# A decoder in three stages on one tile: centring split from 1/sqrt(var) in the norms, biases carried forward, fold and fillers placed anew

**Profile.** One profiled execution on the slowest core, in us unless ns is written; L12 is line 12 of the kernel. 1 busy time (PEld: TensorE's weight loads), 2 busy tenths in 40 slices (PEclk: granted clock), 3 DMA queues, 4 the chain that ended last, 5 costly groups with the idle time before them and its releaser, 6 DMA issues.

```text
span 309.3 us, 4751 instructions; the slowest of 8 cores (308.0 to 309.3 us)
## 1 busy us (share of the span) xinstructions
PE 267.5 (86%) x1673; PEld 172.6 (56%) x1673; DVE 169.9 (55%) x491; ACT 179.7 (58%) x455; POOL 109.5 (35%) x181
## 2 busy tenths in 40 slices
PE   2998887989889888897999799979987998899886
PEld 1564553666657644344754575466456645754574
DVE  2424434334343335697369737873885388449743
ACT  1334533467666631269556946794588558756862
POOL 1212313223222110395029404920591069008800
PEclk9999999999999999899999999999999999999999
DMA  6999980031343000000022004100500050000000
GB/s 132 297 323 266 311 313 6 2 115 37 123 152 122 2 0 1 0 2 0 1 89 120 1 2 142 64 2 1 205 4 1 0 207 3 2 1 0 0 3 8
DMA packets 4634, 23.66 MB, mean 77 GB/s; under 512 B 897, under 2 KB 1793, under 8 KB 3073
## 3 DMA queue, kind: packets, MB, share of 16 engines
q1 hardware_dynamic: 4610, 23.36, 23.2%
HBM read 23.29 MB, written 0.07 MB: 76 GB/s over the span
## 4 chain that ended last, share of the span: by engine, by line
PE 42%; POOL 21%; ACT 15%; DVE 12%; issue 8%; DMA 1%; SPq 0%; POOLq 0%; DVEq 0%; ACTq 0%
PE ps L244 9%; PE ps L449 6%; POOL inv L960 6%; POOL wf L981 5%; PE ps L305 3%; ACT cc L612 3%; ACT dd L612 3%; PE ps L275 2%; PE ps L310 2%; PE ps L413 2%; POOL wf L985 2%; PE ps L238 2%; POOL ln_r L912 2%; ACT L654 2%; POOL inv L970 2%
## 5 line engine op out<-in xcount | busy, mean ns | idle before, releaser
L244 PE MATMUL ps<-ident_h 128*128 128x512 bf16 x240 | 69.1, 399 | 2.4 <-ACT cc L612 2.2
L912 POOL TENSOR_TENSOR ln_r<-mv,minus_half 128x1 f32<-128x1 f32 x25 | 13.7, 548 | 122.8 <-DVE mv L673 122.8
L960 POOL TENSOR_TENSOR inv<-ss,minus_half 128x4 f32<-128x4 f32 x42 | 42.1, 1019 | 1.0
L244 PEld LDWEIGHTS ps<-ident_h 128*128 128x128 bf16 x240 | 22.0, 103 | 22.4 <-issue 4.1
L449 PE MATMUL ps<-pt,w 128*128 128x128 f32 x192 | 25.1, 279 | 0.0
L404 PE MATMUL ps<-wvo,xs 128*128 128x512 f32 x48 | 23.6, 593 | 0.0
L449 PEld LDWEIGHTS ps<-pt,w 128*128 128x128 f32 x192 | 23.2, 191 | 0.2
L825 DVE TENSOR_TENSOR wf<-ps,tabs 128x512 f32<-128x512 f32 x36 | 23.0, 681 | 0.0
L705 DVE TENSOR_TENSOR yy<-act,ps 128x128 f32<-128x128 f32 x16 | 4.6, 287 | 30.6 <-ACT act L550 21.1
L394 PE MATMUL ps<-w,xs 128*128 128x512 f32 x36 | 19.6, 627 | 2.0 <-DVE wf L814 2.0
L847 DVE TENSOR_REDUCE mx<-ps 128x2 f32<-128x256 f32 x48 | 18.0, 418 | 4.9 <-PE ps L435 4.1
(11 more groups left out here) (193 smaller groups left out, 577.0 us busy)
## 6 DMA issues: line engine op xcount, KB each, us to landing
w<-in_w_dram SPq DMA_DIRECT2D x6, 1557.0 KB, 9.1
wf<-in_wf_dram SPq DMA_DIRECT2D x6, 1024.0 KB, 5.6
w<-in_w_dram SPq DMA_DIRECT2D x7, 768.0 KB, 14.7
w<-in_w_dram SPq DMA_DIRECT2D x1, 576.0 KB, 7.0
qks<-in_qk_scale_dram SPq DMA_DIRECT2D x1, 384.0 KB, 22.1
cst<-in_consts_dram SPq DMA_DIRECT2D x1, 320.0 KB, 7.4
w<-in_w_dram SPq DMA_DIRECT2D x1, 192.0 KB, 4.5
tok<-in_x_dram SPq DMA_DIRECT2D x1, 64.0 KB, 1.7
```

Source lines behind the costliest of these rows:

```text
L244: pe.matmul(ps[bank][:, :].rearrange("p (h t) -> p h t", h=4), ident_h[:, :], ident_h[:, :].unsqueeze(1).to_broadcast([128, 4, 128]), star ...
L912: pool.tensor_tensor(ln_r[:, :], mv[:, 1:2], minus_half[:, :], ALU.pow).then_inc(sem("ln_rstd"), 1)
L960: pool.tensor_tensor(inv3[t][:, h], ss3[t][:, h], minus_half[:, :].to_broadcast([128, 4]), ALU.pow)\
```

**Starting point.**

| What | Value |
|---|---|
| Time, median of 3 runs | 311.56 us |
| The profiled execution: its time, its span | 311.06 us, 309.3 us |
| Busy: PE, DVE, ACT, POOL | 267.5, 169.9, 179.7, 109.5 us |
| The chain that ended last: PE, POOL, ACT, DVE, issue | 42, 21, 15, 12, 8% |
| Fillers | 240 matmuls, 69.1 us; one takes 376 ns at the least, 379 median, 634 at the most |
| Granted clock of TensorE (PEclk) | 9 in every slice of the span but one, which has 8; 1.00 over the blocks |
| Block 0 and block 7, first key matmul to the attention's gelu | 7.88 to 13.29 us, 98.21 to 102.25 us |
| Stage 1, stage 2, stage 3 | to about 110.3, to 128.4, to the end |

**Computes.**

```python
# 1: eight blocks of a linear attention and an FFN, on y = ln(x)
for i in range(8):
    Q, K, v = elu(y@Wq+bq)+1, elu(y@Wk+bk)+1, y@Wv+bv
    V = Q * sum_s(K*v) / (Q * sum_s(K) + 1e-6)
    y = ln(gelu(V@Wo + bo) + y, ln1_s, ln1_b)
    y = ln(gelu(gelu(y@W1 + b1)@W2 + b2) + y, ln2_s, ln2_b)
x = x + y
# 2: cross attention of ln(x) to a context, 4 heads, gated decays, then a norm by heads
x = x + headnorm(decay_attention(ln(x), ctx, ctx))
# 3: z = ln(x); six layers with a window of 32 keys, 16 heads of 64
for i in range(6):
    z = local_attention(shift(z)@Wqkv) @ Wo + z
    u = ln(shift(z), g, b)
    a, gate = split(u@W1 + b1)
    z = (a * gelu(gate))@W2 + b2 + z
x = x + z
```

**Change tried.** The pass that subtracts the mean (`centred`) no longer waits for 1/sqrt(var). PE transposes the centred tile (`turned`), DVE multiplies it by the scale of each feature (`scaled`), and PE spreads 1/sqrt(var) over all partitions by a transpose of the broadcast column (`spread`); DVE multiplies the two (`normed`). In the layers the mean is spread the same way and subtracted from the tile that already lies feature by token. The norm's bias is left out there and added to what follows: W1'b to the FFN's bias, Wv'b, Wk'b and Wq'b to the next block's biases, b itself to the residual through `norm_rows`, each product by a small matmul and a small DVE sum. The fold has one unit in each of blocks 2 to 6, three in block 7 and four in stage 2. Fillers of the blocks and of the layers' norms are mostly removed. The DMA of block 1's weights moves ahead of the constants. ScalarE's copies of the turned tile in stage 2 go to DVE. The diff is cut to its core.

```diff
-FILL_V0, FILL_V, FILL_O, FILL_LN = 2, 4, 1, 7
-FILL_FOLD = 2
+FILL_V = [3, 4, 0, 0, 0, 0, 0, 0]
+FILL_IN, FILL_IN2 = 3, 4
 FILL_S = [0, 0, 2, 2]
-FILL_BACK, FILL_CTX, FILL_QF, FILL_LF, FILL_DD, FILL_CT, FILL_GN = 3, 5, 1, 4, 9, 1, 5
-FILL_XMS, FILL_LN3, FILL_XNF, FILL_UU, FILL_XS = 2, 7, 1, 1, 2
+FILL_CTX, FILL_QF, FILL_LF, FILL_DD = 2, 1, 2, 4
+FILL_UU, FILL_XS = 1, 2
...
-            def turn_norm(ln):
-                pe.wait_ge(sem("xn_ready"), ln + 1)
-                pe.transpose(ps[5][:, 0:S], xn[:, :], ident).then_inc(sem("xnt_ps"), 1)
+            def turned(ln):
+                pe.wait_ge(sem("yc_ready"), ln + 1)
+                pe.transpose(ps[5][:, 0:S], yc[:, :], ident).then_inc(sem("xnt_ps"), 1)
+            def spread(ln, bank):
+                pe.wait_ge(sem("ln_rstd"), ln + 1)
+                pe.transpose(ps[bank][:, 0:S], ln_r[:, 0:1].to_broadcast([128, 128]), ident).then_inc(sem("r_ps"), 1)
...
+            def row_product(n):
+                pe.wait_ge(sem(f"w1_in{n}"), 16)
+                pe.matmul(ps[5][0:1, C_ROW:C_ROW + 2 * D], par1[:, n - 1, P_B2:P_B2 + 1], w1[:, n, W_K:W_K + 2 * D],
+                          start=True, stop=True).then_inc(sem("row_ps"), 1)
+            def column_products(n, first, last):
+                for c in range(first, last):
+                    if c < FC:
+                        w, b = w1[:, n, W_F1 + 128 * c:W_F1 + 128 * c + 128], par1[:, n, P_B1:P_B1 + 1]
+                    else:
+                        pe.wait_ge(sem(f"w1_in{n + 1}"), 16)
+                        w, b = w1[:, n + 1, W_V:W_V + D], par1[:, n, P_B2:P_B2 + 1]
+                    pe.matmul(ps[2][:, C_COLS + c:C_COLS + c + 1], w, b, start=True, stop=True, skip_group_check=True)\
+                        .then_inc(sem("cols_ps"), 1)
+            def residual(src, at):
+                if at is not None:
+                    pe.matmul(ps[4][:, 0:D], ones_row[:, :], norm_rows[:, at:at + D], start=True, stop=False)
+                pe.matmul(ps[4][:, 0:D], src, ident, start=at is None, stop=True).then_inc(sem("res_ps"), 1)
...
-                pe.transpose(ps[4][:, 0:D], xf[:, :], ident).then_inc(sem("res_ps"), 1)
-                row_bias(ps[3][:, 0:D], R_BLOCK + RB * n)
-                fold(n, 0, FILL_V if n else FILL_V0)
+                residual(xf[:, :], NB * (n - 1) + D if n else None)
+                if n == 0:
+                    row_bias(ps[3][:, 0:D], R_BLOCK)
+                if FOLD_BLOCK <= n:
+                    fold(n - FOLD_BLOCK)
+                if 1 <= n < BLOCKS - 1:
+                    row_product(n + 1)
+                keep_clock(FILL_V[n], 6)
                 pe.wait_ge(sem("wos_ready"), n + 1)
                 pe.matmul(ps[3][:, 0:D], ones_col[:, 0:1].to_broadcast([128, S]), wos[:, :], start=False, stop=False)
-                keep_clock(FILL_O, 5)
                 pe.wait_ge(sem("rden_ready"), n + 1)
                 pe.matmul(ps[3][:, 0:D], rden[:, :], wos[:, :], start=False, stop=True).then_inc(sem("o_ps"), 1)
-                fold(n, 1, FILL_LN)
-                turn_norm(ln_block(n, 0))
+                if last:
+                    fold(F_LAST_O)
+                if n == 0:
+                    column_products(0, 0, FC + 1)
+                    row_product(1)
+                else:
+                    column_products(n, 2, FC if last else FC + 1)
+                if n == 0:
+                    pe.wait_ge(sem("norm_rows_in"), 16)
+                pe.wait_ge(sem("src_ready"), 2 * n + 1)
+                pe.matmul(ps[4][:, 0:D], ones_row[:, :], norm_rows[:, NB * n:NB * n + D], start=True, stop=False)
+                turned(ln_block(n, 0))
+                if last:
+                    fetched(n - FOLD_BLOCK)
+                spread(ln_block(n, 0), 6 if last else 1)
                 row_bias(ps[3][:, 0:D], R_BLOCK + RB * n + D)
-                if n >= FOLD_FROM:
-                    pe.wait_ge(sem("fold_sb"), 2 * (3 * (n - FOLD_FROM) + 2))
+                if FOLD_BLOCK <= n:
+                    fetched(F_LAST_O if last else n - FOLD_BLOCK)
                 pe.wait_ge(sem("x1_ready"), n + 1)
                 for c, b in enumerate((6, 7, 0, 1)):
                     pe.matmul(ps[b][:, 0:S], w[:, W_F1 + 128 * c:W_F1 + 128 * c + 128], x1[:, :],
                               start=True, stop=True).then_inc(sem("h_ps"), 1)
-                pe.transpose(ps[4][:, 0:D], x1[:, :], ident).then_inc(sem("res_ps"), 1)
                 for c in range(FC):
                     pe.wait_ge(sem("h_sb"), FC * n + c + 1)
-                    last = pe.matmul(ps[3][:, 0:D], hh[:, c, :], w[:, W_F2 + 128 * c:W_F2 + 128 * c + 128],
-                                     start=False, stop=(c == FC - 1))
-                last.then_inc(sem("f_ps"), 1)
-                if n + 1 < BLOCKS:
+                    m = pe.matmul(ps[3][:, 0:D], hh[:, c, :], w[:, W_F2 + 128 * c:W_F2 + 128 * c + 128],
+                                  start=False, stop=(c == FC - 1))
+                m.then_inc(sem("f_ps"), 1)
+                pe.matmul(ps[4][:, 0:D], x1[:, :], ident, start=False, stop=True).then_inc(sem("res_ps"), 1)
+                if last:
+                    fold(F_LAST_F)
+                else:
                     column_biases(n + 1)
-                fold(n, 2, FILL_LN)
-                turn_norm(ln_block(n, 1))
+                    column_products(n + 1, 0, 2)
+                turned(ln_block(n, 1))
+                spread(ln_block(n, 1), 4)
+                if not last:
+                    row_bias(ps[3][:, 0:D], R_BLOCK + RB * (n + 1))
...
-            pe.wait_ge(sem("fold_sb"), 2 * FOLDS)
-            keep_clock(FILL_BACK, 6)
             pe.wait_ge(sem("const_in"), 16)
             pe.wait_ge(sem("masks_made"), 4)
-            pe.wait_ge(sem("xf_ready"), BLOCKS + 1)
-            pe.transpose(ps[4][:, 0:D], xf[:, :], ident).then_inc(sem("back_ps"), 1)
             pe.wait_ge(sem("ctx_in"), 48)
             pe.matmul(ps[3][:, 0:8], ones_row[:, :], rows[:, R_GATE:R_GATE + 8], start=True, stop=False)
             pe.matmul(ps[3][:, 0:8], ctx_feat[:, :], gates[:, 1, :], start=False, stop=False)
+            pe.wait_ge(sem("xf_ready"), BLOCKS + 1)
+            residual(xf[:, :], NB * (BLOCKS - 1) + D)
             pe.matmul(ps[3][:, 0:8], ctx_feat[:, :], gates[:, 2, :], start=False, stop=False)
-            keep_clock(FILL_CTX, 6)
-            turn_norm(LN_CTX)
-            keep_clock(FILL_QF, 6)
+            keep_clock(FILL_CTX, 2)
+            turned(LN_CTX)
+            spread(LN_CTX, 4)
+            keep_clock(FILL_QF, 2)
...
-            keep_clock(FILL_GN, 6)
-            pe.wait_ge(sem("gn_v_ready"), 1)
-            keep_clock(FILL_GN, 6)
-            pe.wait_ge(sem("gn_rstd"), 1)
-            keep_clock(FILL_GN, 6)
-            turn_norm(LN_LOC)
+            fold(F_GROUP)
+            fold(F_GROUP + 1)
+            pe.wait_ge(sem("h2_taken"), 1)
+            fold(F_GROUP + 2)
+            turned(LN_LOC)
+            spread(LN_LOC, 0)
+            fetched(F_GROUP + 2)
...
-                keep_clock(FILL_XMS, 4)
+                def column_products(first, end):
+                    for c in range(first, end):
+                        at = W_G3 + (DI if c >= 3 else 0) + 128 * (c % 3)
+                        pe.matmul(ps[7][:, c:c + 1], w[:, at:at + 128], par3[:, l, Q_B:Q_B + 1], start=True, stop=True,
+                                  skip_group_check=True).then_inc(sem("cols3_ps"), 1)
+                column_products(0, 2)
                 pe.wait_ge(sem("xms_lo"), l + 1)
                 pe.wait_ge(sem("xms_hi"), l + 1)
                 pe.transpose(ps[X_BANK][:, 0:D], xms[:, :], ident).then_inc(sem("x_ps"), 1)
-                keep_clock(FILL_LN3, 4)
-                turn_norm(ln_layer(l))
+                column_products(2, 6)
+                pe.wait_ge(sem("ln_v_ready"), ln_layer(l) + 1)
+                pe.transpose(ps[5][:, 0:S], mv[:, 0:1].to_broadcast([128, 128]), ident).then_inc(sem("mean_ps"), 1)
                 last = l == LAYERS - 1
                 pe.wait_ge(sem("xmid_ready"), l + 1)
                 if last:
                     pe.matmul(ps[0][:, 0:D], xmid[:, :], ident, start=True, stop=False)
-                    pe.matmul(ps[0][:, 0:D], ones_row[:, :], rows[:, R_B2:R_B2 + D], start=False, stop=False)
                 else:
                     pe.matmul(ps[0][:, 0:S], ident, xmid[:, :], start=True, stop=False)
-                keep_clock(FILL_XNF, X_BANK)
+                spread(ln_layer(l), 6)
+                if last:
+                    pe.matmul(ps[0][:, 0:D], ones_row[:, :], rows[:, R_B2:R_B2 + D], start=False, stop=False)
                 pe.wait_ge(sem("xnf_ready"), l + 1)
...
-                dve.wait_ge(sem("ln_rstd"), ln + 1)
-                dve.tensor_scalar(xn[:, :], src, mv[:, 0:1], ln_r[:, 0:1], ALU.subtract, ALU.mult)\
-                    .then_inc(sem("xn_ready"), 1)
-            def turned_norm(ln, dst, scale, bias, done):
```

(176 more changed lines are left out.)

41 lines of the change are left out of this document (21 added, 20 removed).

**Estimate beforehand.** The prediction took a chain over three engines at each of 25 norms as the bound; savings of 5.1, 1.6, 3.0 and 0.6 us sum to 10.3, giving 301.3 from 311.56, then 302.5 after 1.2 us off the gain; range 298 to 308.5.

**After the run.** Run time went up by 11.1%.

The changed kernel takes 346.1 us (median of 4 runs, 342.67 to 349.35) against 311.64 us before: a ratio of 1.1106, 95% interval 1.1045 to 1.1168. It is 34.5 us slower, and 37.6 us above the top of the predicted range.

A forecast was written before the change was run, and what follows sets the result against it.

The forecast's parts named there:

- The norm's chain: In the 16 block norms: work done during GpSimd's power ends the norm 1.5 us after the variance, not 1.84; saves 5.1 us.
- the filler ahead of the product with the reciprocal: In the blocks: a 0.38 us filler no longer stands ahead of that product; 0.2 us in each of 8 blocks, 1.6 us.
- fillers as padding: At the 25 norms: PE's 86% busy share is padded by fillers, while a chain over three engines sets the time.
- a later rise in blocks 0 and 1: TensorE's clock rises later in blocks 0 and 1; together with new queueing, 1.2 us taken off the gain.
- the strongest way to the other side: In the blocks: without fillers the clock stays at or falls to its lower level; 16 us lost, 317.5 us; no separate chance.
- all ways to a slower kernel together: Whole kernel: slower by over 0.3%, chance 0.11.
- the biases in idle time: The norms' biases move into matmuls and small sums in time that is idle; no cost was given.
- The 0.6 us forecast for the middle stage: Middle stage: fillers and a wait ahead of the residual's transpose go, about 0.6 us saved.
- the shorter norm should have given 3.0 us: In the layers: turning the mean and subtracting early removes a 0.41 us pass and a hop; some 0.5 us, six times.

**Why the prediction was wrong.**

**The main cause.** TensorE's clock falls to its lower level in the eight blocks, because most of the matmuls that do nothing but keep PE active were taken out. On the slowest core the granted clock there went from 1.00 to between 0.60 and 0.67. Taking 148 of the 240 fillers out of the kernel before, and nothing else, gave 336.9 us against 311.1: 25.8 us of the same kind of loss, without one line of the new norm. The other way round, with the small matmuls for the biases left out in both, putting 111 fillers into the changed kernel took it from 340.0 to 306.6 us. That faster kernel still has the moved fold, the earlier DMA and the copies moved to VectorE, so none of these makes the loss by itself.

**The norm's chain was forecast right, where the clock holds.** The prediction said that a norm in the blocks would end 1.5 us after its variance instead of 1.84, and one in the layers 0.5 us earlier. The changed kernel shows 1.49 to 1.51 us in 7 of 16 norms of its slowest core's blocks (1.78 us and more in the others) and 1.39 instead of 1.91 us in the layers. With the small matmuls for the biases left out and fillers in their room, 15 of the 16 norms in the blocks of one core took 1.48 to 1.53 us, most blocks 11.7 instead of 12.6 to 12.7 us, and the kernel 306.6 us. The terms add up: 0.36 us from the first norm of a block, 0.44 from the second, and 0.18 from the attention half (3.86 against 4.04), where the filler ahead of the product with the reciprocal had been priced at 0.2. The second norm had taken 1.96 us before, and the prediction priced all 16 by a first norm, so this term was a little small. That run leaves work out, so it bounds what the norm gives and is not a kernel to use.

**The step that failed first: fillers as padding.** The prediction called the fillers what pads PE's busy share. Its sum has no term for a lower clock in the blocks, only 1.2 us taken off the gain for a later rise in blocks 0 and 1 and for new queueing. But the clock of 1.00 had been measured with 240 fillers in place and said nothing about 56. The fall was named as the strongest way to the other side, and all ways to a slower kernel together were given a chance of 0.11.

**Its price was too small as well.** That way was priced from block 0's attention half, 1.37 us longer at the low clock, at 2 us a block and 317.5 us in all. (16 us on top of the forecast's own sum would have been 317.3 us, on top of its 302.5 us 318.5.) A block in the middle took 3.45 us longer (16.12 against 12.67). The term left out is PE's queue: at the low clock a fold unit takes 2.08 us instead of 1.16, and the row product, a new matmul that carries a norm's bias into the next block, 1.01 instead of 0.59. Both stand ahead of the output product, and it starts 2.56 us after its weights are ready. In block 0 before, only two fillers stood there.

**The step that failed second: the biases in idle time.** The prediction said that the biases move into small matmuls and sums in time that is idle, and gave them no cost of their own. That time was idle for the chain, but it was the fillers' time. With all bias products kept and seven fillers in each norm slot the kernel took 337.1 us: in a block at the higher clock PE was 0.80, 0.89 and 1.23 us late at three places of the chain, and the block took 14.41 us. With 4 and 1 fillers in the two slots it took 342.0 us, and the same fillers without the products 316.3 us. Starting from the changed kernel instead, leaving out the products alone gave 340.0 us. So the two causes do not add: missing fillers suffice for most of the loss, and the products keep fillers from curing it.

**Stage 2 and the layers.** The 0.6 us forecast for the middle stage was not isolated. In the layers the shorter norm should have given 3.0 us. Where the clock held, a layer took 29.33 us instead of 29.78 (from norm to norm, core 1), which is 2.7 us over six layers. But the clock dips there as well: on the slowest core, at 0.95, a layer took about 30.7 us. All layers together took 180.7 to 181.2 us on six cores and 186.4 to 186.5 on two, against 180.8 to 180.9 before. With fillers and without the column products they took 177.6 us on four of the eight cores and at most 179.5, so the 3 us were there to be had.

**Open.** Whether a matmul of one column or one row keeps the clock less well than a filler of the same duration, or only takes its place, was not told apart. In the layers the one-column products seem to help the clock rather than harm it: with them the granted clock from 200 to 310 us was 0.94 to 0.98 and the layers took 180.7 to 186.5 us; without them, with the same fillers, it was 0.94 to 0.95 and 183.6 to 187.0 us. PE was busy for 38.06 of 40 us at a granted clock of 0.90 in the run with products and seven fillers, and for 35.52 of 40 us at 1.00 in the kernel before, so its busy share does not say. The moved fold was not undone by itself; its share of the queue is read from one block only.

**What to carry to other kernels.**

A granted clock of 1.00 is a result of all that PE issues, the idle work included: whoever shortens a chain and removes fillers in the same change must take the price of the lower clock from rows as the likeliest case, not as the rival. An operation that moves into PE's idle time is not free if it stands in the queue ahead of something urgent, and at the lower clock that queue is longer just when it matters (here 1.7 to 1.8 times as long for the same matmuls). Split such a change: first the shorter norm with the fillers kept, then the biases, then fillers one slot at a time with the clock's row beside each.

**What the runs showed of the hardware.**

A PE that is hardly ever idle can stay mostly at the low clock. In the changed kernel it was busy for 39.30 of 40 us at a granted clock of 0.60, as the slow matmuls fill the time that was idle: it got through 168 matmuls there, against 185 in 33.24 busy us before. The section on oscillation ("HAM oscillation — how this bites in real kernels") of the Trainium skill's page "TensorE: Matmul & The Clock Gate" describes a clock that falls and rises again with each round of a loop whose waits leave PE idle. The traces agree in that the mean lies between the levels: the FFN's first products, one form throughout, took 275 to 582 ns, median 421, where before they took 275 to 377, median 275.

The spread between cores grew with it: 331.0 to 345.3 us, where all eight lay within 308.0 to 309.3 us before, with the same instructions on each. Here the time was set by the program while the clock held; with a clock that comes and goes each core had its own.
